# Odd adjacency rows: from transposes by DMA to transposes on TensorE in rounds 0 and 1

## The diff under test

The 26 odd units are no longer transposed by the SyncE queue's DMA from the bytes in adj8_b to adjT. TensorE transposes each from adj8_b into a PSUM bank that the round doesn't use (6 and 7 in round 0, 2 and 3 in round 1), ahead of the matmuls of a step, and VectorE copies it to adjT behind the product of the step after. 13 units lie in each of the two rounds: in round 0 at steps 1 to 23, in round 1 at steps 3 to 22. A unit's cast now waits until TensorE has transposed the unit two before it. The SyncE queue only loads, and issues the load of R for round 2 behind the last load of adjacency.

```diff
-    ODD_AT = [1 + u * 46 // 25 for u in range(2 * Q)]
+    ODD_AT = [[1 + u * 22 // 12 for u in range(Q)], [3 + u * 19 // 12 for u in range(Q)]]
...
         def odd_unit(r, t):
-            return ODD_AT.index(r * NT + t) if r * NT + t in ODD_AT else None
+            return r * Q + ODD_AT[r].index(t) if r < 2 and t in ODD_AT[r] else None
+
+        ODD_BANK = [6, 2]
...
-            def load_odd(u):
-                sp.wait_ge(s_cast, UNITS_A + u - 1)
-                if is_last(u // 2, 1):
-                    sp.wait_ge(s_apad, u % 2 + 1)
-                load_adj(u // 2, 1, u % 2)
-
-            def transpose_odd(u):
-                i, g = u // 2, u % 2
-                sp.wait_ge(s_cast, UNITS_A + u + 1)
-                sp.dma_start(adjT_b[:, HS[g]:HS[g] + HB[g], (Q + i) * P:(Q + i + 1) * P],
-                             adj8_b[:, HS[g] * 2 * P:(HS[g] + HB[g]) * 2 * P].bitcast(BF16),
-                             transpose=True).then_inc(s_od[g], HALVES)
-
-            for u in range(2):
-                load_odd(u)
+            def stage_b_adj(i, g):
+                sp.wait_ge(s_cast, i * 2 + UNITS_A + g - 1)
+                if is_last(i, 1):
+                    sp.wait_ge(s_apad, g + 1)
+                load_adj(i, 1, g)
+
+            for g in range(2):
+                stage_b_adj(0, g)
             sp.wait_ge(s_rtc, 1)
             sp.dma_start(r_dram, r_T).then_inc(s_rout, HALVES)
-            for u in range(NT):
-                if u + 2 == 2 * MOVED:
+            for i in range(1, Q):
+                if i == MOVED:
                     sp.wait_ge(s_rout, HALVES)
                     sp.wait_ge(s_low, 1)
                     sp.wait_ge(s_ks, 1)
                     load_r(1)
-                if u + 2 < NT:
-                    load_odd(u + 2)
-                transpose_odd(u)
+                for g in range(2):
+                    stage_b_adj(i, g)
             sp.wait_ge(s_p, NT)
             load_r(2)
-            for g in range(2):
-                sp.wait_ge(s_od[g], Q * HALVES)
+            sp.wait_ge(s_cast, UNITS)
             sp.dma_start(w_nb_raw, W_nb.rearrange("(k p) n -> p k n", p=P)).then_inc(s_wnb, HALVES)
...
+            sp.wait_ge(s_g, UNITS)
             load_w_line(0)
...
# ScalarE, cast
-                if b and i:
-                    act.wait_ge(s_od[g], i * HALVES)
-                elif b or not early(i):
-                    act.wait_ge(s_g, u - 1 if b == 0 else UNITS_A)
+                if b or not early(i):
+                    act.wait_ge(s_g, u - 1)
...
# VectorE
+            def odd_copy(r, u):
+                copy_half(u // 2, u % 2, 1, UNITS_A, s_g, s_gev, bank=ODD_BANK[r])
+
             def round_(r):
...
                 if r == 2:
-                    for g in range(2):
-                        dve.wait_ge(s_od[g], Q * HALVES)
+                    dve.wait_ge(s_gev, UNITS)
...
                     p_step(r, t)
                     if t == 0 and r:
                         denominators(r - 1)
+                    if t and odd_unit(r, t - 1) is not None:
+                        odd_copy(r, odd_unit(r, t - 1))
...
# TensorE
             def round_(r):
+                if r == 1:
+                    pe.wait_ge(s_gev, UNITS_A + Q)
+                if r == 2:
+                    pe.wait_ge(s_gev, UNITS)
...
                 for t in range(NT):
+                    u = odd_unit(r, t)
+                    if u is not None:
+                        if r == 1 and u == Q:
+                            pe.wait_ge(s_ev, OWN)
+                        adj_half(u // 2, u % 2, 1, adj8_b, ODD_BANK[r])
```

More of the change, by code:

```diff
@@ L85, in gnn_two_layers @@
     ROUNDS = len(ORD)
-    ODD_AT = [1 + u * 46 // 25 for u in range(2 * Q)]
-    assert Q == 13
+    ODD_AT = [[1 + u * 22 // 12 for u in range(Q)], [3 + u * 19 // 12 for u in range(Q)]]
+    assert len(ODD_AT) * Q == NT and Q == 13
     assert sum(HB) == Q and H * FH == C == 512 and N % 2 == 1
@@ L123, in gnn_two_layers @@
         adjT_f8 = adjT[:, :, :, :].bitcast(F8)
-        adjT_b = adjT[:, :, :, :].rearrange("p q n b -> p q (n b)").bitcast(BF16)
         adjT16 = adjT[:, :, :, :].rearrange("p q n b -> p q (n b)").bitcast(U16)
@@ L309, in gnn_two_layers @@
         s_gev = sem("adj_half_copied")
-        s_od = [sem(f"odd_adj_half{s}_transposed") for s in range(2)]
         s_top = sem("tops_done")
```

## What the kernel has to compute

```python
def _layernorm(x, axis=-1):
    m = jnp.mean(x, axis=axis, keepdims=True)
    v = jnp.var(x, axis=axis, keepdims=True)
    return (x - m) / jnp.sqrt(v + eps)
...
    # --- layer 0: graph attention, 4 heads of 128 ---
    h = jnp.maximum(_layernorm(x, axis=-1), 0.0)
    ...
        h = (x @ W).reshape(-1, H, OUT_F)
        attn_s = jnp.sum(h * a_self, axis=-1)
        attn_n = jnp.sum(h * a_neighs, axis=-1)
        scores = attn_s.T[:, :, None] + attn_n.T[:, None, :]
        scores = scores * M[None, :, :]            # M is adj
        scores = jnp.where(scores >= 0, scores, ALPHA * scores)
        scores = jnp.where(adj[None, :, :] > 0, scores, NEG_INF)
        attention = jax.nn.softmax(scores, axis=-1)
        h_prime = jnp.einsum('hij,jhf->ihf', attention, h)
    x = x + h_prime
    # --- layer 1: mean over at most 64 neighbours ---
    h = jnp.maximum(_layernorm(x, axis=-1), 0.0)
    ...
        nb_mean = (keep @ h) / jnp.maximum(cnt, 1.0)
        xj = jax.nn.leaky_relu(nb_mean @ W_nb.T + b_nb)
        xi = jax.nn.leaky_relu(h @ W_line.T + b_line)
    x = x + xi + jnp.where(cnt > 0, xj, 0.0)
```

## The kernel as it stood

| | before |
|---|---|
| time, median of 3 | 1071.3 us (1065.75 to 1072.0) |
| the profiled execution: its time, its span | 1071.3 us, 1069.5 us |
| granted TensorE clock, mean | 0.995 |
| PE (TensorE matmul) busy | 1037.9 us (97%) |
| DVE (VectorE) busy | 704.6 us (66%) |
| ACT (ScalarE) busy | 251.5 us (24%) |
| p_step on DVE (L945), x208, mean | 1954 ns |
| first and last start of p_step | 127.7 us, 613.1 us |

### Its profile

The page is one execution under the profiler, slowest core; times in us unless marked ns, Lnnn a source line. Parts: engine busy times, 40 slices in busy tenths (PEclk is TensorE's granted clock), DMA queues, the critical chain, the costliest instruction groups (busy, mean ns, idle before and its releaser), DMA issues.

```text
span 1069.5 us, 25787 instructions
## 1 busy us (share of the span) xinstructions
PE 1037.9 (97%) x11217; PEld 753.3 (70%) x11217; DVE 704.6 (66%) x937; ACT 251.5 (24%) x509; POOL 106.6 (10%) x97
## 2 busy tenths in 40 slices
PE   7999899998999999999999989999999999999998
PEld 6665599998999999999999944555444444444443
DVE  4787599997889999899998878888412112112112
ACT  4888644541022010401010133333200000000000
POOL 2333000010000000000000034444100000000000
PEclk9999999999999999999999999999999999999999
DMA  6888499694010000000010032222111111111111
GB/s 205 282 300 280 159 278 271 176 236 143 2 34 3 2 34 2 34 2 35 2 31 2 2 109 99 92 90 74 64 55 40 59 40 40 59 40 47 52 40 40
DMA packets 52906, 95.04 MB, mean 89 GB/s; under 512 B 25696, under 2 KB 27856, under 8 KB 52811
## 3 DMA queue, kind: packets, MB, share of 16 engines
q1 hardware_dynamic: 49067, 86.78, 26.8%
q10 hardware_dynamic: 3744, 6.82, 1.7%
HBM read 74.36 MB, written 13.68 MB: 82 GB/s over the span
## 4 chain that ended last, share of the span: by engine, by line
PE 85%; DMA 6%; DVE 3%; ACT 3%; issue 1%; SPq 1%; POOL 0%; ACTq 0%; DVEq 0%; POOLq 0%
PE ps L1361 28%; PE ps L1278 12%; PE ps L1276 12%; PE ps L1279 12%; PE ps L1189 6%; PE ps L1188 6%; PE ps L1190 6%; DMA adjT<-aux 3%; PE ps L1168 2%; DMA slots<-in_adj_dram 2%; DVE work L945 2%; ACT slots L741 1%; ACT aux L673 1%; PE ps L1175 1%; PE ps L1227 1%
## 5 line engine op out<-in xcount | busy, mean ns | idle before, releaser
L945 DVE SCALAR_TENSOR_TENSOR work<-work,words,adjT 128x1664 f32<-128x1664 f32 x208 | 406.0, 1954 | 37.8 <-PE ps L1279 29.6
L1361 PE MATMUL ps<-slots,adjT 128*128 128x512 f16 x1352 | 294.6, 380 | 0.0
L1276 PE MATMUL ps<-work 128*128 128x129 f16 x1352 | 237.0, 221 | 9.2 <-DVE work L945 8.8
L1361 PEld LDWEIGHTS ps<-slots,adjT 128*128 128x128 fp8e4 x1352 | 130.0, 96 | 164.5
L1276 PE MATMUL ps<-slots,work 128*128 128x129 f16 x1352 | 234.6, 220 | 4.2 <-DVE work L945 3.1
L1278 PE MATMUL ps<-work 128*128 128x129 f16 x1352 | 237.0, 224 | 0.0
L1279 PE MATMUL ps<-work 128*128 128x129 f16 x1352 | 236.8, 220 | 0.0
L1278 PE MATMUL ps<-slots,work 128*128 128x129 f16 x1352 | 234.5, 223 | 0.0
L1279 PE MATMUL ps<-slots,work 128*128 128x129 f16 x1352 | 234.4, 219 | 0.0
L1146 DVE SCALAR_TENSOR_TENSOR work<-ps,rcnt,work 128x512 f32<-128x512 f32 x26 | 19.5, 751 | 232.2 <-PE ps L1361 232.2
L1276 PEld LDWEIGHTS ps<-work 128*128 128x128 bf16 x1352 | 132.8, 98 | 10.8 <-issue 7.0
(11 more groups left out here) (137 smaller groups left out, 1073.6 us busy)
## 6 DMA issues: line engine op xcount, KB each, us to landing
slots<-in_adj_dram SPq DMA_DIRECT2D x25, 767.5 KB, 5.4
slots<-in_adj_dram SPq DMA_DIRECT2D x15, 896.0 KB, 5.6
aux<-in_adj_dram SPq DMA_DIRECT2D x10, 896.0 KB, 4.9
z_rows<-work ACTq DMA_DIRECT2D x26, 256.0 KB, 2.0
work<-z_rows SPq DMA_DIRECT2D x26, 256.0 KB, 2.7
aux<-in_x_dram SPq DMA_DIRECT2D x25, 256.0 KB, 3.8
work<-in_x_dram SPq DMA_DIRECT2D x25, 256.0 KB, 2.6
out_dram<-work SPq DMA_DIRECT2D x25, 256.0 KB, 2.1
```

What stands on the lines that cost most here:

```text
L945: nc.vector.scalar_tensor_tensor(out=Pt[:, s, :], in0=R[:, r % 2, :], scalar=words[:, 1, h, i + s * Q:i + s * Q + 1], in1=adjT[:, i, c * C ...
L1276: nc.tensor.matmul(acc(r, m), p_hi, high, start=(fst and m % TPB == 0), stop=False, skip_group_check=True)
L1361: ins = nc.tensor.matmul(ps[:, s, :], edges, y16[:, 0:H, j // 2 + j % 2 * Q, part, :], start=(j == 0 and part == 0), stop=(j == NT - 1 and ...
```

## On the chip

Change in run time: +0.52%.

| | before | after |
|---|---|---|
| time, median of 19 runs each | 1069.8 us | 1074.1 us |
| ratio, 95% interval | | 1.0052 (1.0038 to 1.0065) |
| the profiled execution: its time, its span | 1071.3 us, 1069.5 us | 1075.9 us, 1074.1 us |
| PE busy | 1037.9 us | 1043.8 us |
| DVE busy | 704.6 us | 715.1 us |

The kernel is slower, by 0.52% or 5.6 us (4.1 to 7.0); the two medians alone differ by 4.4 us. The forecast was 1083 us.

What follows compares the result with a forecast made beforehand. The prediction took VectorE to bound rounds 0 and 1, with TensorE's added transposes hidden. From 1071.3 us it added 15.1 for copies, took off 3.9 and 1.4 for recoveries and added 2 for late casts: 1083 us, range 1077 to 1091.

Steps and rivals of the forecast that it cites:

- VectorE sets the pace, TensorE has a little slack and VectorE none: Rounds 0 and 1: VectorE needs 2.30 us a step, TensorE 2.23; with the change 2.59 against 2.42, so transposes stay hidden.
- The term for the copies: Rounds 0 and 1: 26 evictions on VectorE at 0.58 us each add 15.1 us, straight on the engine setting the pace.
- The term for late casts: Rounds 0 and 1: TensorE, working in order, stands at transposes whose cast has not ended; an estimated 2 us.
- What came back, 3.9 + 1.4 us: Ahead of round 2: issuing R's load earlier ends VectorE's 3.9 us idle; TensorE's lower clock there gives back about 1.4 us.
- one way to a change inside 1%: Whole kernel: casts always in time and both recoveries whole give 1081 us; chance of ending within 1% 0.42.

## Review

### Why the prediction was wrong

**Main cause.** The change costs what it adds to TensorE, not what it adds to VectorE. In rounds 0 and 1 TensorE was the full engine before the change: one matmul started every 57.5 ns, and 39 of them a step make 2.24 us, the pace at which the products on VectorE came (2.24 us). The change puts 169 transposes in that row, at 56 ns each: 9.5 us. From the first to the last product of the two rounds the time went from 117.16 to 126.72 us, +9.56. With every unit transposed twice, and nothing more on VectorE, it grew by another 9.17 us, and the kernel went from 1.0052 to 1.0118 of before. Round 1 alone, whose clock was full in all of them, holds 84 of the transposes, 4.7 us at 56 ns: it took 57.24 us before, 61.80 with the change and 66.48 with every unit transposed twice. With the change, but its copies on VectorE cut to four columns, the rounds stayed at 126.41 us, and the kernel at 1.0058.

**The step that failed: "VectorE sets the pace, TensorE has a little slack and VectorE none".** From it followed that the copies cost their full time and that the transposes stay hidden; it was the other way round. The step added the durations of VectorE's rows, 1.95 + 0.35 = 2.30 us a step, and compared them with TensorE's 2.23. But the rows overlap: the next instruction starts 1.87 us after a product's start and 0.26 us after that of a K*h part. VectorE needs 2.13 us a step, less than TensorE. Its busy time of 29.55 in 30 us held some 0.11 us of waiting in each step, under the tail of the row before. (TensorE's 2.23 is 0.01 too small: 525 matmuls in 30 us take in the four that were under way at the start.) The cross-check was in the same row: 30 us for 525 matmuls are 13.46 steps, or 2.23 us a step, which is less than the 2.30 that VectorE was said to need. An engine can't need more for a step than the step takes.

**The term for the copies, 15.1 us.** As busy time it was right (15.2 us measured), but the time was lost on the other engine. A copy puts the next start off by 0.47 to 0.54 us; with one in every second step VectorE needs about 2.13 + 0.25 = 2.38 us on average, TensorE 2.24 + 0.18 = 2.42. The copies fit under TensorE, barely. In place of this term there should have been 9.6 us for the transposes, 5.5 less.

**The term for late casts, 2 us** (TensorE standing at a transpose whose cast has not ended). It was 0: TensorE stood idle 0.0 us ahead of its transposes. ScalarE had waited for the DMA transposes 49 us before, and with those gone it was ahead.

**What came back, 3.9 + 1.4 us** (VectorE's wait for the load of R ahead of round 2, and TensorE's lower clock after it). The two waits were right and their sizes a little high. The step from round 1 to round 2 went from 5.83 to 2.34 us, 3.49 back, and rounds 2 to 7 took 0.83 us less, together 4.3 in place of 5.3. The kernel before started round 2 at a granted clock of 0.73 for 5 us, after TensorE had stood idle; after the change it was 1.00. The forecast was right that the wait was R's: before, the last DMA transpose landed 2.1 us after the start of the last product of round 1, in time for a step of 2.34, and R 5.8 us after it. But it put this down to the place of R's load behind the last transpose, and that is not the whole. With R's load moved ahead of the last four transposes in the kernel before, nothing was gained (1.0001 of before): the step fell to 3.15 us, and a wait of 4 us for a K*h part came up in round 1 instead. What sat on the path was the whole chain of load, cast and DMA transpose, which ended as late as the round did. With the DMA transposes cut to one block each, R's place left as it was and nothing added on TensorE or VectorE, the step was 2.34 us and the kernel at 0.9966 (0.9946 to 0.9986). This chain, taken off, is the gain in the change.

**The sum.** 9.56 - 3.49 - 0.83 = 5.24 us; measured 5.6 (4.1 to 7.0). Forecast 11.8: 5.5 too much for the copies and 2 for casts, and 1 too much in return. The forecast had one way to a change inside 1%, with casts in time and all 5.3 us recovered, at 1081 us. The casts were in time, but the measured time lies below even that, because the 15.1 us of copies turned into 9.6 us of transposes.

### What to carry to other kernels

Before two engines at nearly the same pace are compared, measure what an instruction costs by the distance from its start to the next one's where nothing is waited for, not by its duration, and check that no engine is said to need more per step than the step takes. For TensorE look at the distance from one matmul's start to the next: where they follow each other without a break (here 55 to 62 ns from 160 to 180 us), everything added there costs its full length, however small the share, and what is added on the engine beside it may be free. A DMA queue that runs "beside" the work is part of the path when its chain ends with the round: here moving one load in it gained nothing, and taking work off it gained 3.6 us.

### What the runs showed of the hardware

A 128x128 bf16 transpose in a stream of matmuls cost TensorE 56 ns, about as much as a matmul of 129 columns (57.5 ns), though its row says 223 ns. Transposing every unit twice into the same bank cost no more than twice: 9.56 us for the first 169 transposes, 9.17 for the second. In the kernel before a DMA transpose of 6 or 7 such blocks took 2.8 to 9.0 us from issue to landing, beside the loads of the adjacency. Each VectorE row of these rounds ran 0.08 to 0.09 us into the next, whatever its length (0.15 to 1.95 us). The granted clock at the start of round 0 was 0.51, 0.71, 0.80 or 1.00 over the first 5 to 10 us in different executions. It was worth 1.6 us of round 0 with the change (62.71 us from its first to its last product at 0.80, 61.10 at 1.00 in the same kernel with R's load late) and 1.4 us without it (59.09 at 0.51 with short DMA transposes, 57.68 at 0.71 before), so that round 1 is the better stretch to compare: 57.24 us before, 57.23 with short DMA transposes, 61.80 with the change, 61.80 with short copies and 66.48 with every unit transposed twice.
